# Cached rows moved beside the gelus, their lower halves on GpSimd

**Profiler page.** How to read it: one execution, slowest core, us unless ns; L and a number is a source line. 1 busy time by engine, 2 the same in 40 slices (tenths; PEclk the granted TensorE clock), 3 DMA queues, 4 the chain that set the end, 5 groups by cost and what they waited for, 6 DMA issues and landing times. The chain is left out here.

```text
span 2891.9 us, 86041 instructions
## 1 busy us (share of the span) xinstructions
PE 2685.2 (93%) x27500; PEld 1813.2 (63%) x27500; DVE 2042.1 (71%) x5511; ACT 2095.6 (72%) x5577; POOL 1239.6 (43%) x1737
## 2 busy tenths in 40 slices
PE   1789788799999999999999999999999999999999
PEld 1454444366666666666666666666666666666664
DVE  5667677577777777777776777777777777777774
ACT  4546545387777777777777777777777777777773
POOL 4010110255555555555544444445444455555532
PEclk7999999899999999999999999999999999999999
DMA  5646555533333344433333434333334433333333
GB/s 185 192 147 232 168 171 173 211 122 120 121 125 127 120 152 137 157 120 120 120 123 116 165 127 153 120 120 120 125 128 164 145 123 120 120 121 125 128 127 120
DMA packets 110580, 405.59 MB, mean 140 GB/s; under 512 B 16275, under 2 KB 41171, under 8 KB 77011
## 3 DMA queue, kind: packets, MB, share of 16 engines
q0 software_dynamic: 38720, 273.17, 27.7%
q1 hardware_dynamic: 71826, 132.01, 13.8%
HBM read 349.55 MB, written 47.19 MB: 137 GB/s over the span
## 5 line engine op out<-in xcount | busy, mean ns | idle before, releaser
L1272 DVE SCALAR_TENSOR_TENSOR PH<-SS,st,PH 128x544 f16<-128x544 f32 x512 | 463.3, 905 | 1.3 <-ACT PH L1190 1.3
L1190 ACT ACTIVATE PH<-SS,st 128x544 f16<-128x544 f32 x512 | 382.7, 747 | 67.1 <-DVE st L1268 58.9
L109 PE MATMUL bank<-PT,KV 128*128 128x128 f16 x2048 | 370.2, 219 | 35.7 <-ACT PT L1197 35.7
L1259 DVE COPY SS<-SN 128x32 f32<-128x32 f32 x512 | 125.6, 245 | 387.0 <-PE bank L111 366.3
L1148 ACT ACTIVATE SS<-SS,st 128x544 f32<-128x544 f32 x512 | 388.4, 759 | 0.1
L1260 DVE CUSTOM_DVE_ANT_0 SS<-bank,MK,mnew 128x512 f32<-128x512 f32 x512 | 381.1, 744 | 0.0
L1442 PEld LDWEIGHTS bank<-ident,PH 128*128 128x128 f16 x4096 | 293.6, 98 | 123.9 <-issue 12.5
L111 PE MATMUL bank<-PT,KV 128*128 128x128 f16 x2048 | 369.5, 219 | 0.0
L110 PE MATMUL bank<-PT,KV 128*128 128x128 f16 x2048 | 369.5, 219 | 0.0
L1196 ACT ACTIVATE PT<-bank 128x512 f32<-128x512 f32 x512 | 303.2, 592 | 72.7 <-PE bank L1443 72.5
L1051 POOL DMA_INDIRECT KV<-kv_split,ic x256 | 298.1, 1164 | 107.0 <-issue 77.2
(11 more groups left out here) (278 smaller groups left out, 7591.0 us busy)
## 6 DMA issues: line engine op xcount, KB each, us to landing
wqkv<-in_bulk SPq DMA_DIRECT2D x72, 512.0 KB, 4.3
w_split<-wqkv SPq DMA_DIRECT2D x80, 256.0 KB
kv_split<-wqkv SPq DMA_DIRECT2D x128, 128.0 KB
wqkv<-w_split SPq DMA_DIRECT2D x24, 512.0 KB, 4.6
WO<-w_split SPq DMA_DIRECT2D x16, 512.0 KB, 5.3
VN<-VH SPq DMA_DIRECT2D x256, 32.0 KB, 1.8
YT<-in_x SPq DMA_DIRECT2D x4, 1024.0 KB, 6.4
x_rows<-X SPq DMA_DIRECT2D x4, 1024.0 KB, 4.3
```

What stands on the lines that cost most here:

```text
L109: pe.matmul(psum, left(0), right(0), start=first, stop=False, skip_group_check=True)
L1190: act.activation(PH[:, j % 2, 0, :], SS[:, j % 2, :], ACT.Copy, scale=st[:, j % 2, 4:5]).then_inc(s["ph_hi"], 1)
L1272: dve.scalar_tensor_tensor(PH[:, j % 2, 1, :], SS[:, j % 2, :], st[:, j % 2, 4:5], PH[:, j % 2, 0, :], ALU.mult, ALU.subtract).then_inc(s[ ...
```

**Timings so far.**

- measured: 2895.36 us, median of 3 (2893.89 to 2897.27)
- profiled execution: 2893.71 us, span 2891.9 us
- busy share of the span: PE 93%, DVE 71%, ACT 72%, POOL 43%
- early layers' groups: about 100 to 480 us

**Reference program.**

```python
x = x + L0_ffn(einsum('bct,bcd->bdt', x, L0_w[cond]))       # low-rank experts, softmax router
x = x + L1_ffn(x @ W1.T + bias + lora_of_sequence(x))       # 16 heads: up 32->128, gelu, down 128->32
x = x + L2_ffn(einsum('bct,bcd->bdt', x, L2_w[cond]))       # W2 + experts weighed by softmax(q.k)
x = x + L3_ffn(L3_cond(x))                                  # attention over paged cache, then linear + LoRA
# x: 64 sequences x 32 rows x 512; attention: 32 query heads, 8 key heads, head size 128, 512 cached rows
```

**Patch.** The 18 pieces of a group come in another order: 3 of weights, 8 of cache, 7 of weights. So pieces 3 to 10, which lie beside the wide product and the heads, are all of the cache, and these take a scale of 1. GpSimd makes their lower halves with a plain subtraction, at the end of its program of the group; VectorE makes those of the weights only. Piece 11 moves from head 14 to the first query and key product, beside piece 12. The load of the next group's rows is issued one piece earlier. SyncE waits for each lower half on the semaphore of the engine that makes it.

```diff
-    IN_FFN = {2: (7,), 5: (8,), 8: (9,), 11: (10,), 14: (11,)}
-    IN_QK = ((12,), (13, 14), (15,), (16,))
-    LAST_UP = 11
+    IN_FFN = {2: (7,), 5: (8,), 8: (9,), 11: (10,)}
+    IN_QK = ((11, 12), (13, 14), (15,), (16,))
+    LAST_UP = 10
+    KV0 = 3
+
+    def is_kv(i):
+        return KV0 <= i < KV0 + KG
+
+    def nth(i):
+        return i - KV0 if is_kv(i) else i if i < KV0 else i - KG
...
                 def store_piece(g, i):
                     m = i % RB
+                    n = nth(i)
-                    for h, done in enumerate((s["bulk_hi"], s["bulk_lo"])):
-                        sp.wait_ge(done, g * GP + i + 1)
+                    for h in range(2):
+                        if h == 0:
+                            sp.wait_ge(s["bulk_hi"], g * GP + i + 1)
+                        elif is_kv(i):
+                            sp.wait_ge(s["rows_lo"], g * KG + n + 1)
+                        else:
+                            sp.wait_ge(s["bulk_lo"], g * WG + n + 1)
...
             def _(pool):
...
+                    for i in range(KV0, KV0 + KG):
+                        pool.wait_ge(s["bulk_hi"], g * GP + i + 1)
+                        pool.tensor_tensor(spl[:, i % RB, 1, :], raw[:, i % RB, :], spl[:, i % RB, 0, :], ALU.subtract).then_inc(s["rows_lo"], 1)
...
             def _(dve):
...
-                            dve.scalar_tensor_tensor(spl[:, m, 1, :], raw[:, m, :], 1.0 if i < KG else WS, spl[:, m, 0, :],
+                            dve.scalar_tensor_tensor(spl[:, m, 1, :], raw[:, m, :], WS, spl[:, m, 0, :],
                                                      ALU.mult, ALU.subtract).then_inc(s["bulk_lo"], 1)
...
                     def biased(c):
...
-                        bulk_lo(3 + c)
...
                     def head(k):
...
-                        bulk_lo(*IN_FFN.get(k, ()))
...
-    parts = [x for g in range(NG) for x in (kv[g * kg:(g + 1) * kg], w3[g * wg:(g + 1) * wg])]
+    parts = [x for g in range(NG) for x in (w3[g * wg:g * wg + 3], kv[g * kg:(g + 1) * kg], w3[g * wg + 3:(g + 1) * wg])]
```

More of the change, by code:

```diff
@@ L397, in early_layers @@
                  "up_mm gelu gh_hi gh_hi_odd gh_lo dn_mm tt_hi tt_lo op_mm xb qk_mm qs pr sc hh_mm hh o2_mm x_out "
-                 "bulk_hi bulk_lo bulk_in0 bulk_in1 bulk_in2 split_out0 split_out1 split_out2 marked").split()
+                 "bulk_hi bulk_lo bulk_in0 bulk_in1 bulk_in2 split_out0 split_out1 split_out2 rows_lo").split()
         s = {n: sem(n) for n in names}
@@ L417, in store_piece @@
                     m = i % RB
-                    for h, done in enumerate((s["bulk_hi"], s["bulk_lo"])):
-                        sp.wait_ge(done, g * GP + i + 1)
-                        if i < KG:
+                    n = nth(i)
[6 more added lines that the diff above has]
+                            sp.wait_ge(s["bulk_lo"], g * WG + n + 1)
+                        if is_kv(i):
                             for q in range(QP):
-                                row = ((i % MP) * QP + q) * (PAGES * PS)
-                                sp.dma_start(dram["kv"][ds((g * (KG // MP) + i // MP) * P + row, P), h * 512:h * 512 + 512],
+                                row = ((n % MP) * QP + q) * (PAGES * PS)
+                                sp.dma_start(dram["kv"][ds((g * (KG // MP) + n // MP) * P + row, P), h * 512:h * 512 + 512],
                                              spl[:, m, h, q * 512:(q + 1) * 512]).then_inc(split_out[m], 16)
                         else:
-                            sp.dma_start(dram["w3"][ds(g * WG + (i - KG), 1), :, h * CH:(h + 1) * CH].rearrange("o p c -> (o p) c"),
+                            sp.dma_start(dram["w3"][ds(g * WG + n, 1), :, h * CH:(h + 1) * CH].rearrange("o p c -> (o p) c"),
                                          spl[:, m, h, :]).then_inc(split_out[m], 16 * QP)
@@ L480, in _ @@
                     pool.wait_ge(s["ll_mm"], g * U + U)
-                    pool.tensor_tensor(tick[0:U * R, 2:3], w["hmask"][:, 0:1], w["hmask"][:, 0:1], ALU.add).then_inc(s["marked"], 1)
+                    pool.tensor_tensor(tick[0:U * R, 2:3], w["hmask"][:, 0:1], w["hmask"][:, 0:1], ALU.add)
                     for u in range(U):
@@ L495, in bulk_hi @@
                             act.wait_ge(split_out[m], turn * 32 * QP + 32 * QP)
-                            act.activation(spl[:, m, 0, :], raw[:, m, :], ACT.Copy, scale=1.0 if i < KG else WS).then_inc(s["bulk_hi"], 1)
+                            act.activation(spl[:, m, 0, :], raw[:, m, :], ACT.Copy, scale=1.0 if is_kv(i) else WS).then_inc(s["bulk_hi"], 1)
                     def split_x(k):
```

**Forecast.** VectorE was taken to limit the first stage's feed-forward part, with ScalarE close behind. Four groups gaining 3.5 - 0.3 us each, about 13 us, gave 2882 us, range 2874 to 2891; faster by over 0.2%: 0.82.

**Outcome.** The kernel needs nearly the same time, 0.32% less.

The kernel after the change takes 2884.0 us (median of 12), the kernel before 2896.14 us (median of 12). The ratio is 0.9968, with a 95% interval of 0.9954 to 0.9981: 9.3 us less, somewhere between 5.5 and 13.3. The two medians lie further apart, 12.1 us; two of the twelve executions after took 2898.52 and 2902.34 us.

A forecast was written before the change was run, and what follows sets the result against it.

The forecast's parts named there:

- The 13 us that it summed: First stage: four groups, each gaining 3.5 us less 0.3 us, about 13 us in all, giving 2882 us.
- five pieces on GpSimd and one elsewhere: Feed-forward part: six lower halves of 1.22 us leave VectorE, five to GpSimd, piece 11 to later products; about 18.9 us remain.
- 3.5 us back: Feed-forward part of each first-stage group: of 6.2 us of TensorE's idle time, 3.5 us would be regained.
- 6.5 us a group: TensorE's idle time ahead of the down products, waiting for gelu lower halves: 21.4 us over 3.3 groups.
- the six that it counted: Bulk lower halves that VectorE makes in the 30 us feed-forward window, 226 to 256 us, at 1.22 us each.
- The limit passes to ScalarE and to the chain gelu, upper half, lower half, product.: Feed-forward part after the change: VectorE no longer the limit at about 18.9 us; ScalarE has 22.2 us, TensorE 23.8.
- The three pieces ahead of the feed-forward part: Pieces ahead of the feed-forward window, beside a full TensorE: taking their lower halves off VectorE returns nothing.
- GpSimd's time: One lower half on GpSimd takes about 2.5 us, 1.3 more than on VectorE, from 1.27 us for 128x512.
- the case that the prediction feared: GpSimd takes about 4 us a piece, loads land late, ScalarE waits 1 to 2 us before gelus: 2899 us; within 0.2%: 0.11.
- The price in the query and key products: Two pieces beside the first product make piece 14 wait for its load: perhaps half a microsecond a group, 0.3 summed.

**Why the prediction was right.**

It said 2882 us, within 2874 to 2891, and faster. The median measured is 2884.0 us, the ratio 0.9968 (0.9954 to 0.9981). The 13 us that it summed lie at the upper end of the 5.5 to 13.3 measured.

**The main cause.** In the first stage TensorE waits for the lower halves of the gelus, and VectorE makes them late because a lower half of a bulk piece stands ahead of them in its program. The change takes these pieces out of the way, and TensorE's waits for gelu halves fell from 24.2 to 12.3 us over the four groups; with either part of the change alone they were 18.0 to 18.3. The feed-forward part of a group, from the first gelu to the upper half of its last result, fell from 28.6 us (29.2 in two groups where the clock dropped) to 25.4 in every group: 13.9 us in all, of 15.1 us that the four groups lost in the profiled executions.

**Two parts, of about the same size.** The prediction put five pieces on GpSimd and one elsewhere into one sum and gave the whole to VectorE's load. The runs split it. With GpSimd's lower halves but piece 11 back at head 14, the feed-forward part took 26.9 us; with piece 11 moved but every lower half on VectorE, 27.1; with both, 25.4. So the lower halves on GpSimd are worth 1.7 us a group (27.1 - 25.4), and piece 11's place 1.5 (26.9 - 25.4). The place works through one wait: piece 11 kept TensorE waiting 2.58 us for the last gelu, now it is 1.10. Put behind head 15 instead of beside the query products, it left the part at 25.4 us and the kernel at 2880.91, ratio 0.9955 (0.9938 to 0.9971): it only must not stand ahead of the last gelu.

**Each part alone shows no gain clear of noise.** GpSimd's halves without the move gave 0.9991 (0.9982 to 1.0001). There part of the loss is shown: the 2.58 us wait remained, the granted clock fell behind it in all four groups, and 12.63 us of work became 13.6 to 14.3, which is 4.5 us more than before, of 7.2 gained. The move alone gave 0.9995 (0.9985 to 1.0004) with the new order of the pieces and 0.9992 (0.9981 to 1.0003) with the old one, although the feed-forward part was 1.5 us shorter in each group (2.1 where the clock had dropped before) and the clock behind it full. In the one trace of each, gain was lost in other places: 4.0 us ahead of the gelus in one, 4.9 us after the four groups and 2.5 us in the products behind the feed-forward parts in the other.

The record shows a lower granted clock along with this. In the trace with the 4.0 us the third group's stretch ahead of the gelus took 47.65 us at 0.79, where before it took 44.56 at 0.85. Over the whole span the mean granted clock was 0.9774 and 0.9775 with the move alone (10 executions each), 0.9765 with GpSimd's halves alone (10), 0.9786 in the kernel before (21) and 0.9798 with both parts (12). From 0.9798 to 0.9775 is 0.0023 of some 2890 us, up to 6.6 us by an estimate from these figures, where the ratios lie 7 to 8 us apart. That the clock is the whole cause is not shown: the two long executions with both parts, 2898.52 and 2902.34 us, had 0.981. Why it was lower with one part alone stays open.

**The size of a group's gain.** Forecast 3.5 us back; measured 3.2 in the groups at full clock and 3.8 in the two whose clock had dropped. The 3.5 was judged between bounds and not worked out from a row, and the clock had no place in it, so that it came so near is in part luck. TensorE's idle time was put at 6.5 us a group by counting 3.3 groups in the stretch read, which held 60 of the 64 products, 3.75 groups; over all four it is 24.2 / 4 = 6.05. The 30 us that the prediction read hold seven bulk halves; the six that it counted are those inside the part, where VectorE's busy time fell from 24.94 to 18.49 us.

**"The limit passes to ScalarE and to the chain gelu, upper half, lower half, product."** The second half of this is the larger one. With ScalarE's work in the part cut from 20.7 to 17.9 us, the part shrank by 0.97 us only, and ScalarE's waits for TensorE's products grew by 1.7.

**The three pieces ahead of the feed-forward part.** Forecast: they lie beside a full TensorE and return nothing. Right, and it holds for the fourth as well: with GpSimd on pieces 7 to 10 alone the part stayed at 25.44 us and the kernel at 2884.18 (ratio 0.996, 0.9947 to 0.9972). The change moves twice as many halves as it needs.

**GpSimd's time.** Estimated at 2.5 us a piece, measured 2.13. The row it was taken from, 1.27 us for 128x512, is an addition of two float32 tiles, not a subtraction. ScalarE never waited for a load between the gelus, so the case that the prediction feared, loads landing late behind a slow GpSimd, did not occur. The Trainium skill (GPSIMD Engine Reference, section "Reconciling with measured numbers") has 4497 ns for a sum of two float32 inputs of 2048 columns; half of that, 2.25 us, is an estimate for 1024. The 2.13 here, with one input and the output in float16, is near it. The same page (section 1, Specifications) says that GpSimd contends with VectorE instructions that run in a 2-port performance mode or have two inputs in SBUF. The second kind did not run beside GpSimd's pieces in the third group: VectorE's gelu halves there have one input in PSUM. The trace shows no contention with these: GpSimd's 32 pieces lie between 2.121 and 2.132 us, and the gelu halves take 0.69 us before and after.

**The price in the query and key products.** Forecast: two pieces beside the first of these products make piece 14 wait for its load, half a microsecond a group (0.3 in the sum). ScalarE did wait 3.41, 1.57 and 1.11 us for loads there in the third group, and the lower half behind the softmax came 1.1 us later, counted from the scaling of the first product. But TensorE was still busy with other products; VectorE's wait for these shrank from 1.44 to 0.36 us, and the rest of that group after the feed-forward part took 42.09 us before and after. The price was zero in that group, and at most 0.4 us in any of the four. It is not always so small: with piece 11 in the same place and GpSimd on pieces 7 to 10 alone, the rest of the group took 43.2, 42.7, 42.4 and 42.6 us at full clock, 2.6 us more over the four groups than 42.09 each, and in the first TensorE waited 2.3 us for 1.4 at its end. With piece 11 behind head 15 it took 42.09 in all four. So the forecast's price exists, and that place avoids it.

**What to carry to other kernels.**

A filler job on the engine that makes the next product's operand costs time where TensorE waits behind it (four lower halves, 4.9 us of VectorE's time, cost 1.7 us a group), and nothing where it doesn't (the four beside the wide product): read each place's wait ahead of the product, and move those few pieces only. Look first at the last step of a stage, where no other product fills TensorE's wait; moving one piece there was worth nearly as much as taking four lower halves away elsewhere. And try the parts of a change alone and together, with a trace of each: here each shortened the stage, and only together was a gain in the kernel's time clear of noise.

**What the runs showed of the hardware.**

With piece 11 at head 14 TensorE waited 2.58 us for the last gelu's lower half, at the end of the feed-forward part. In the kernel with GpSimd's lower halves this wait was followed by a lower TensorE clock in all four groups (in the third the granted clock was 0.76 and 0.81 over 8 us, where before and behind it was 1.00; that is a mean of the levels of 1.2 and 2.4 GHz). In the kernel before the same wait was followed by it in two of four groups. It cost 1.3 us a group there (0.63 in the part, 0.67 behind it) and 1.6 to 1.7 in the other kernel. Where the last wait was 1.10 us, in the profiled executions of six kernels, no group showed it. So shortening this wait by 1.5 us was worth up to twice that.
